# Sorted experts: turning the next rows a chunk earlier, moving the weight splits, and adding buffers

## What was changed

TensorE turns the rows of the next pass after the second chunk, and ScalarE copies them after the second chunk's hidden part. In the lists of ScalarE and VectorE the split of the down weights comes first, the first half of the next pass's in weights after the first silu (on VectorE after the first product), and the second half after the fourth. The product of silu and up has four buffers in place of two, one for each chunk. The raw weights have three buffers in place of two, and the loop over the passes is unrolled six times in place of twice. TensorE waits for the remainder of each half of the in weights at the product that reads it.

```diff
-        raw, weights_in = both(sb, "raw", [P, IN_COLS + DOWN_COLS]), both(sem, "weights_in")
+        RAWS = 3
+        raw = [sb(f"raw{r}", [P, IN_COLS + DOWN_COLS]) for r in range(RAWS)]
+        weights_in = [sem(f"weights_in{r}") for r in range(RAWS)]
...
-            silu, hidden = both(sb, "silu", [P, ROWS]), both(sb, "hidden", [P, ROWS])
+            silu, hidden = both(sb, "silu", [P, ROWS]), [sb(f"hidden{c}", [P, ROWS]) for c in range(HC)]
...
-                with engine.Fori(0, (PASSES - 3) // 2) as pair:
...
+                SIX = 2 * RAWS
+                period(0, 0, 0, 1, 1, 0, True, False)
+                with engine.Fori(0, (PASSES - 2) // SIX) as n:
+                    for k in range(1, SIX + 1):
+                        period(n * SIX + k, k % 2, k % RAWS, n * RAWS + ((k + 1) // 2 + 1), n * 2 + ((k + 1) // RAWS + 1),
+                               n * RAWS + (k + 1) // 2, False, False)
+                for b in range((PASSES - 2) // SIX * SIX + 1, PASSES):
...
                 gather_rows(1)
+                gather_weights(RAWS - 1)
...
-                        if c == 0 and b + 2 < PASSES:
+                        if c == 0 and b + RAWS < PASSES:
                             pool.wait_ge(down_lo_ready, b + 1)
-                            gather_weights(b + 2)
+                            gather_weights(b + RAWS)
...   ScalarE
-                def period(b, u, loads, outs, first, last):
+                def period(b, u, r, rows, loads, outs, first, last):
+                    split_down(b, u, r)
                     take_silu(b, u, 0)
-                    split_down(b, u)
+                    if not last:
+                        split_in(b + 1, 1 - u, (r + 1) % RAWS, loads, 0)
                     take_silu(b, u, 1)
                     keep_hi(b, u, 0)
                     if not last:
-                        split_in(b + 1, 1 - u, loads, 0)
+                        keep_rows(b + 1, 1 - u)
                     take_silu(b, u, 2)
-                    keep_hi(b, u, 1)
+                    take_silu(b, u, 3)
                     if not last:
-                        split_in(b + 1, 1 - u, loads, 1)
-                    take_silu(b, u, 3)
-                    keep_hi(b, u, 2)
-                    if not last:
-                        keep_rows(b + 1, 1 - u)
-                    keep_hi(b, u, 3)
+                        split_in(b + 1, 1 - u, (r + 1) % RAWS, loads, 1)
+                    for c in range(1, HC):
+                        keep_hi(b, u, c)
...   VectorE
-                def period(b, u, loads, outs, first, last):
+                def period(b, u, r, rows, loads, outs, first, last):
+                    split_down(b, u, r)
                     multiply(b, u, 0)
-                    split_down(b, u)
-                    multiply(b, u, 1)
                     if not last:
-                        split_in(b + 1, 1 - u, 0)
-                    multiply(b, u, 2)
+                        split_in(b + 1, 1 - u, (r + 1) % RAWS, 0)
+                    for c in range(1, HC):
+                        multiply(b, u, c)
                     if not last:
-                        split_in(b + 1, 1 - u, 1)
-                    multiply(b, u, 3)
+                        split_in(b + 1, 1 - u, (r + 1) % RAWS, 1)
                     split_last(b, u)
                     if not first:
                         keep_result(b - 1, 1 - u, outs)
...   TensorE, raise_rows
                         pe.wait_ge(x_kept, b + 1)
-                        pe.wait_ge(in_lo_ready, b * CD + CD)
+                        pe.wait_ge(in_hi_ready, b * CD + CD)
...
+                            if c == 0 and part == 0 and w is in_lo:
+                                pe.wait_ge(in_lo_ready, b * CD + k + 1)
...   TensorE, period
-                        if c == 2 and not last:
-                            turn_rows(b + 1, 1 - u, loads)
+                        if c == 1 and not last:
+                            turn_rows(b + 1, 1 - u, rows)
```

More of the change, by code:

```diff
@@ L1682, in passes @@
             def passes(engine, period):
-                period(0, 0, 1, 0, True, False)
-                with engine.Fori(0, (PASSES - 3) // 2) as pair:
[L1686 to L1692, removed]
+                SIX = 2 * RAWS
[5 more added lines that the diff above has]
+                for b in range((PASSES - 2) // SIX * SIX + 1, PASSES):
+                    period(b, b % 2, b % RAWS, (b + 1) // 2 + 1, (b + 1) // RAWS + 1, (b + 1) // 2, False, b == PASSES - 1)
             @block.sync
@@ L1709, in gather_weights @@
                 def gather_weights(b):
-                    pool.indirect_dma_start(raw[b % 2][:], None, io["w_all"],
+                    pool.indirect_dma_start(raw[b % RAWS][:], None, io["w_all"],
                                             bass.IndirectOffsetOnAxis(ap=weight_rows[:, b:b + 1], axis=0)
-                                            ).then_inc(weights_in[b % 2], DMA)
+                                            ).then_inc(weights_in[b % RAWS], DMA)
                 def gather_rows(b):
@@ L1729, in _ @@
                         pool.wait_ge(hi_ready, b * HC + c + 1)
-                        nc.gpsimd.tensor_tensor(hidden_lo[u][:, c, :], hidden[c % 2][:], hidden_hi[u][:, c, :],
+                        nc.gpsimd.tensor_tensor(hidden_lo[u][:, c, :], hidden[c][:], hidden_hi[u][:, c, :],
                                                 ALU.subtract).then_inc(lo_ready, 1)
-                        if c == 0 and b + 2 < PASSES:
+                        if c == 0 and b + RAWS < PASSES:
                             pool.wait_ge(down_lo_ready, b + 1)
-                            gather_weights(b + 2)
+                            gather_weights(b + RAWS)
             @block.scalar
@@ L1740, in keep_rows, with split_in, split_down @@
                     nc.scalar.copy(x_t[u][:], turned[u][:]).then_inc(x_kept, 1)
-                def split_in(b, u, loads, k):
+                def split_in(b, u, r, loads, k):
                     if k == 0:
-                        act.wait_ge(weights_in[u], loads * DMA)
-                    nc.scalar.activation(in_hi[u][:, k, :, :], raw_in[u][:, k, :, :], ACT.Copy, scale=W_SCALE).then_inc(in_hi_ready, 1)
-                def split_down(b, u):
+                        act.wait_ge(weights_in[r], loads * DMA)
+                    nc.scalar.activation(in_hi[u][:, k, :, :], raw_in[r][:, k, :, :], ACT.Copy, scale=W_SCALE).then_inc(in_hi_ready, 1)
+                def split_down(b, u, r):
                     act.wait_ge(lowered_ready, b * GROUPS + 2)
-                    nc.scalar.activation(down_hi[u][:], raw_down[u], ACT.Copy, scale=W_SCALE).then_inc(down_hi_ready, 1)
+                    nc.scalar.activation(down_hi[u][:], raw_down[r], ACT.Copy, scale=W_SCALE).then_inc(down_hi_ready, 1)
                 def take_silu(b, u, c):
@@ L1761, in keep_hi @@
                     at = slice(0, P if c < HC - 1 else HALF)
-                    nc.scalar.copy(hidden_hi[u][at, c, :], hidden[c % 2][at, :]).then_inc(hi_ready, 1)
-                def period(b, u, loads, outs, first, last):
+                    nc.scalar.copy(hidden_hi[u][at, c, :], hidden[c][at, :]).then_inc(hi_ready, 1)
+                def period(b, u, r, rows, loads, outs, first, last):
+                    split_down(b, u, r)
                     take_silu(b, u, 0)
-                    split_down(b, u)
+                    if not last:
+                        split_in(b + 1, 1 - u, (r + 1) % RAWS, loads, 0)
                     take_silu(b, u, 1)
@@ L1769, in period @@
                     if not last:
-                        split_in(b + 1, 1 - u, loads, 0)
+                        keep_rows(b + 1, 1 - u)
                     take_silu(b, u, 2)
-                    keep_hi(b, u, 1)
+                    take_silu(b, u, 3)
                     if not last:
-                        split_in(b + 1, 1 - u, loads, 1)
-                    take_silu(b, u, 3)
-                    keep_hi(b, u, 2)
-                    if not last:
-                        keep_rows(b + 1, 1 - u)
-                    keep_hi(b, u, 3)
+                        split_in(b + 1, 1 - u, (r + 1) % RAWS, loads, 1)
+                    for c in range(1, HC):
+                        keep_hi(b, u, c)
                 keep_rows(0, 0)
                 for k in range(CD):
-                    split_in(0, 0, 1, k)
+                    split_in(0, 0, 0, 1, k)
                 passes(act, period)
@@ L1790, in _, with split_in, split_down @@
                 dve.sem_inc(result_kept, 2)
-                def split_in(b, u, k):
+                def split_in(b, u, r, k):
                     dve.wait_ge(in_hi_ready, b * CD + k + 1)
                     cut = lambda a: a[:, k, :, :].rearrange("p b h -> p (b h)")
-                    nc.vector.scalar_tensor_tensor(cut(in_lo[u]), cut(raw_in[u]), W_SCALE, cut(in_hi[u]),
```

(23 more changed lines are left out.)

## The program it belongs to

```python
def _L0_ffn_ref(x, W_up, W_gate, W_down, gate_inp):
    E, K = (16, 4)             # 16 experts, 4 per token
    C, H = (256, 448)
    xf = x.reshape(b * t, c)   # here 32 * 64 = 2048 tokens of 256
    logits = xf @ gate_inp.T
    topv, topi = jax.lax.top_k(logits, K)
    w = jax.nn.softmax(topv, axis=-1)
    dense_w = zeros((n, E)).at[arange(n)[:, None], topi].set(w)
    u = jnp.einsum('nc,ehc->neh', xf, W_up)
    g = jnp.einsum('nc,ehc->neh', xf, W_gate)
    h = jax.nn.silu(g) * u
    return jnp.einsum('neh,ech,ne->nc', h, W_down, dense_w)
```

## Where the time went without the edit

| what | value |
|---|---|
| median of 3 runs | 2940.36 us (2936.5 to 2947.7) |
| the profiled execution's own time | 2946.12 us |
| its span in the trace | 2944.3 us |
| mean granted clock of TensorE over the span | 0.907 |
| busy over the span: TensorE products / VectorE / ScalarE / GpSimd | 83% / 75% / 48% / 55% |
| stage of the expert passes in the span | about 1799 to 2200 us |
| granted clock of TensorE in that stage | 0.99 |
| data moved in that stage | 230 GB/s, with the DMA engines busy 0.66 of the time |

### Its profile

How to read it: one execution, slowest core, us unless ns; L and a number is a source line. 1 busy time by engine, 2 the same in 40 slices (tenths; PEclk the granted TensorE clock), 3 DMA queues, 4 the chain that set the end, 5 groups by cost and what they waited for, 6 DMA issues and landing times. The chain is left out here.

```text
span 2944.3 us, 50590 instructions
## 1 busy us (share of the span) xinstructions
PE 2456.1 (83%) x15369; PEld 1305.0 (44%) x15369; DVE 2221.1 (75%) x3992; ACT 1419.5 (48%) x2759; POOL 1621.9 (55%) x1109
## 2 busy tenths in 40 slices
PE   7999599999999999999699965999970688688754
PEld 4444132222233222332266654878760345466643
DVE  6888678778887877878499856777766587677667
ACT  2111355555555555555243335777761344354455
POOL 1666567777777777776355523777757444200022
PEclk9999799999999999999887857999995799788877
DMA  5000010000001000000000016666653000000000
GB/s 171 1 0 0 22 30 26 22 22 22 22 22 33 22 22 22 22 22 11 0 1 0 0 37 220 232 238 233 239 177 97 17 0 0 1 1 0 1 8 21
DMA packets 57246, 149.69 MB, mean 51 GB/s; under 512 B 14624, under 2 KB 31072, under 8 KB 50912
## 3 DMA queue, kind: packets, MB, share of 16 engines
q0 software_dynamic: 14352, 88.49, 8.9%
q1 hardware_dynamic: 42832, 60.45, 6.9%
HBM read 119.74 MB, written 16.52 MB: 46 GB/s over the span
## 5 line engine op out<-in xcount | busy, mean ns | idle before, releaser
L943 ACT ACTIVATE xa0a_probs<-xa0a_score 128x512 f32<-128x512 f32 (+1 forms) x832 | 455.8, 598 | 412.4 <-PE xa0a_score L1036 411.6
L790 DVE TENSOR_REDUCE xa0a_part_max<-xa0a_wide 128x1 f32<-128x400 f32 (+1 forms) x1024 | 517.2, 566 | 159.7 <-PE xa0a_wide L1014 159.7
L741 POOL TENSOR_TENSOR xa0a_pool_added<-xa0a_pool_added,xa0a_probs 128x1024 f32<-128x1024 f32 x224 | 553.8, 2472 | 45.8 <-ACT xa0a_probs L943 31.9
L1047 PE MATMUL xa0a_value<-xa0a_probs,xa0a_values 128*64 128x512 f32 (+1 forms) x1664 | 443.3, 618 | 0.0
L1034 PE MATMUL xa0a_score<-xa0a_q_twice,xa0a_k_parts 128*128 128x512 f16 (+1 forms) x832 | 321.7, 387 | 10.9 <-ACT xa0a_probs L943 9.7
L1036 PE MATMUL xa0a_score<-xa0a_q_shift,xa0a_k_ones 128*128 128x512 f16 (+1 forms) x832 | 316.5, 380 | 0.0
L1034 PEld LDWEIGHTS xa0a_score<-xa0a_q_twice,xa0a_k_parts 128*128 128x128 f16 (+1 forms) x832 | 81.7, 98 | 357.5 <-ACT xa0a_probs L943 296.8
L1869 PE MATMUL moep_made<-moep_x_t,moep_in_hi 128*128 128x256 f16 x1316 | 200.4, 276 | 40.8 <-ACT moep_x_t L1740 36.7
L741 POOL TENSOR_TENSOR xa0a_pool_added<-xa0a_probs 128x1024 f32<-128x1024 f32 x32 | 75.3, 2353 | 266.2 <-ACT xa0a_probs L943 266.2
L1730 POOL TENSOR_TENSOR moep_hidden_lo<-moep_hidden,moep_hidden_hi 128x256 f16<-128x256 f32 x141 | 140.3, 1000 | 87.2 <-ACT moep_hidden_hi L1762 86.6
L1014 PE MATMUL xa0a_wide<-xa0a_k_parts,xa0a_q_twice 64*128 64x401 f16 (+1 forms) x512 | 142.8, 342 | 18.3 <-DVE xa0a_part_max L790 12.8
(11 more groups left out here) (352 smaller groups left out, 5731.8 us busy)
## 6 DMA issues: line engine op xcount, KB each, us to landing
xa_kv<-in_ctx SPq DMA_DIRECT2D x32, 384.0 KB
lowered_rows<-moep_result SPq DMA_DIRECT2D x47, 256.0 KB, 3.1
xa0a_q_twice<-xa_queries SPq DMA_DIRECT2D x64, 128.0 KB, 2.3
xa0f_tall<-in_fold_tall SPq DMA_DIRECT2D x16, 384.0 KB, 3.2
xa0a_q_shift<-xa_queries SPq DMA_DIRECT2D x32, 128.0 KB, 2.2
keep_x<-in_x SPq DMA_DIRECT2D x4, 512.0 KB, 5.0
token_rows<-moer_rows SPq DMA_DIRECT2D x16, 128.0 KB, 1.7
keep_w_gating<-in_w_gating SPq DMA_DIRECT2D x1, 2048.0 KB
```

Source lines behind the costliest of these rows:

```text
L741: nc.gpsimd.tensor_tensor(pool_added[:], so_far[:], probs[(c + j) % SLOTS][:], ALU.add).then_inc(pool_adds, 1)
L790: nc.vector.tensor_reduce(part_max[:, i // 4, i % 4:i % 4 + 1], wide[(FILLS + i) % RING][:, 0:n], AX_X, ALU.max).then_inc(wide_read, 1)
L943: nc.scalar.activation(probs[slot][0:rows, half * HALF_Q:(half + 1) * HALF_Q], score[half][0:rows, :], ACT.Exp).then_inc(probs_ready, 1)
L1047: last = nc.tensor.matmul(value[half * D_C:(half + 1) * D_C, :], values[j][0:n, c, :], probs[(c + j) % SLOTS][0:n, half * HALF_Q:(half + 1 ...
```

## Timing with the edit

Run time went down by 1.5%.

The changed kernel takes 2897.68 us as the median of 4 runs (2892.84 to 2902.55), against 2941.56 us before (2936.5 to 2947.7, 4 runs): 43.9 us less, a ratio of 0.985 with a 95% interval of 0.9823 to 0.9877. The median lies 0.3 us under the range that was given.

What follows compares the result with a forecast made beforehand. TensorE was taken to bound the expert passes, with only its idle time to win: 0.86 - 0.25 = 0.6 us a pass, 28 us over 46 periods, so 2940 - 28 = 2912 us, range 2898 to 2930 us.

Steps and rivals of the forecast that it cites:

- Which waits would go: Ahead of a pass's first chunk: early turn removes TensorE's 36.7 us copy wait, third raw buffer ScalarE's 22.4 us weight wait.
- The chain named as the next bound: Round a pass: last silu 0.38, half 0.95, remainder 1.25, 45 products and turns 4.8; 7.4 us in all, hand-overs excluded.
- What stays idle: TensorE in the expert passes: 0.2 to 0.3 us a pass stays idle of 0.86, so 0.6 us is won.
- TensorE's own time: TensorE in the expert passes: busy 7.67 us a pass, 360.43 of 401.00 us; only 40.6 us idle can be won.
- The way to slower: Moved splits in ScalarE's and VectorE's queues delay the second half's remainder: 0.5 us a pass more, 2963 us; slower chance 0.07.

## Looking back

### Why the prediction was wrong in size and right in direction

The main cause of the result: in nearly every pass TensorE sets the length by its own work alone, because every chain round the pass was brought under it. Before, passes of 7.83 us and of 8.4 to 9.2 us alternated, 8.30 us in the mean from the third on; after, 41 of 46 take 7.43 us without a wait. From the first pass to the last the stage fell from 391.7 to 350.9 us, 40.8 us, against 43.9 us by which the median fell. The forecast was a gain of 28 us, to 2912 us; the measured 2897.68 us are 14 us less.

**Which waits would go: right.** The forecast was that the earlier turn removes the wait for the copy of the turned rows and the third raw buffer the wait for weights. The 36.7 and 22.4 us of those waits are gone from the trace. With the late turn put back alone the changed kernel takes 2939.4 us, 42 us more, and with two raw buffers in place of three 2998.91 us, 101 us more.

**The chain named as the next bound: right in path, and its size in part by luck.** The forecast named a chain through the last silu, the second half of the weights and its remainder, at 7.4 us. With TensorE waiting for both remainders at its first product this chain does set the pass, at 7.93 us, and the kernel takes 2919.96 us. Waiting at the product that reads each lets five products of 0.107 us run ahead (four start within 0.43 us in the timeline): 7.93 - 5 x 0.107 = 7.4 us. The forecast reached the same 7.4 us without hand-overs. In the changed kernel its products and turns take 4.65 us from the sixth product to the end of the last chunk, not 4.8, and the remainder 1.09 us, not 1.25; the hand-overs, about 0.3 us, make up for both. In the changed kernel this chain no longer binds: TensorE's own 7.43 us do.

**What stays idle: mis-sized.** The step that failed was "I leave 0.2 to 0.3 us a pass idle", taken because 7.4 us looked too near to TensorE's own time with the hand-overs left out. That was 11.5 us over 46 periods; it measured 0.0 us in 41 of them and 3.4 us in the whole stage. The chain fits under TensorE with its hand-overs, by a few hundredths of a microsecond by the sum above. Part of it is the remainder that became shorter, from 1.249 to 1.084 us in the mean, which the forecast held fixed. An error the other way was smaller: of the 40.6 us of idle time that the forecast counted, 36.7 us lay ahead of passes, the rest behind the last one.

**TensorE's own time: held fixed, and it fell.** "What can be won is TensorE's idle time" put the busy time at nothing to win. It fell from 355.0 to 347.5 us for the same products, so of the 40.8 us of the stage 33.3 were idle time and 7.5 busy time. A pass with one wait counted 7.60 us busy, a pass without one 7.43 us; the three late passes of the changed kernel that do wait once count 7.61 us again. The forecast's 7.67 us a pass, busy time divided by the passes, was therefore no floor; the repeat of a pass that never waits is, 7.43 us. The Trainium skill, "Perfetto Trace Analysis", section "Identifying the Most-Contended Engine", says that the busy share of matmuls is a poor measure of headroom, since pipelined instructions look smaller in the trace; this trace agrees with its 7.5 us.

**The way to slower: it did not happen.** It was that the moved splits push the second half's remainder so late, last in the lists of ScalarE and VectorE, that each pass waits for it. That wait did show in other kernels, but it costs less than what it replaced, and it is shorter, not longer, where the splits are moved. In the kernel before with the third raw buffer and the early turn, with the splits in their old places and one wait for both remainders, the pass takes 8.09 us, under the 8.30 us of before, and the kernel 2926.19 us. With the splits moved and four buffers of products, but still one wait, it takes 7.93 us. The later wait, worth 22 us, removes the rest.

**A simpler reading that fell: that removing the two waits of the profile is the whole gain.** The third raw buffer alone gave 26 us and the early turn alone 13 us, but both together gave 16 us (2926.19 against 2942.06 us), not 39. The early copy stands ahead of the weight splits in ScalarE's list and delays them by its 1.0 us, so the wait for the copy becomes a wait for the second half's remainder, and a pass takes 8.09 us.

Left open: what the four buffers of products, the moved splits and the sixfold loop do by themselves; none was run alone. With the sixfold loop and three raw buffers the old lists repeat at 7.82 us, the shorter pass of the twofold loop.

### What to carry to other kernels

When several in-order engines feed TensorE, write down every loop that runs round one pass, through each list, and compare it with the time that TensorE needs when it never waits; the profile names only the loop that ends last, and removing it shows the next. Two parts that help alone can hinder together, and a part that is needed can look idle, so test the parts in the order that they leave behind, not only in the old one. Wait for an operand at the instruction that reads it: here putting one wait back five products earlier cost 22 of the 44 us.

### What the runs showed of the hardware

A gather of 1.44 MB (128 rows of 2816 float32) takes a median of 6.6 to 7.3 us from issue to landing in the traces of these kernels, near to a whole pass of 7.43 us. Two raw buffers leave a gather no slack when the list asks for the weights early: the changed kernel with two of them took 9.5 us a pass, 2 us more. The Trainium skill, "Perfetto Trace Analysis", section "Optimization Strategy", reads the same gap repeated on the engine that should be saturated as a possible lack of buffers; the trace agrees for the further 0.6 to 1.4 us of idle TensorE in one of two passes, which the third raw buffer alone removed, and not for the 0.2 us ahead of every pass, which stayed with that buffer and went only with the early turn and the later wait for the remainder.

VectorE's remainder of 128x896 took 1.07 or 1.09 us in the changed kernel, and from 1.08 up to 1.60 us with the old lists. GpSimd's issue of a weight gather took 0.96 us in the changed kernel, where but for one it met no remainder. In the kernel before and in the one with the third raw buffer alone, 64 issues that began 0.4 us after a remainder had begun took 1.63 us, and the remainders of those passes 1.2 and 1.6 us. The 21 issues of the kernel before that began 0.2 to 0.9 us ahead of a remainder took 0.96 us, and so did 44 in the kernel with the early turn alone, 0.5 to 0.9 us ahead; the remainders right behind them took 1.09 us. So in these traces the order in which the two began goes with the cost, and not that they ran at the same time; no run isolated why.
